# Front loads split in four, and copies of two adjacent PSUM banks in one instruction

## The diff under test

The three loads of the front become four on the same queue: up factors of round 0 (320 KB); up factors of round 1 (320 KB); down factors of round 0 with wi (576 KB); the first two rows of x with down factors of round 1 (448 KB). PSUM is allocated as four pairs of adjacent banks, in the same order of tables. One ScalarE instruction now copies the up tables 0 and 1, another 4 and 5, and one VectorE instruction 2 and 3; VectorE copies 6 and the first half of 7, ScalarE the second half of 7. Each copy of the down tables takes a pair. The pairs of round 1 follow the ReLU of rows 1 and 5; before, single copies followed rows 1, 3, 5 and 7. The counts that are waited for change with it.

```diff
--- before.py
+++ after.py
@@ -17,14 +17,14 @@
 SLOT_SEEN = EARLY
 LOADED_AHEAD = 4
 PE_LOADED_AHEAD, PE_LOADED_FROM = 12, 2
-COPY_BEHIND = (1, 3, 5, 7)
+COPY_BEHIND = (1, 5)
 FROM_PSUM = 4
 HALF = F // 2
-NEXT = F + FIRST * S + (F + D)
-COPIES_BEFORE_UP = (1, 2, 3)
-
-
-def build(nc, xt_1, xt_2, x_0, x_1, ids, up_0, up_1_down_0, wi_rows_down, wo_t, out):
+NEXT = FIRST * S + (F + D)
+COPIES_BEFORE_UP = (1, 1, 2)
+
+
+def build(nc, xt_1, xt_2, x_0, x_1, ids, up_0, up_1, down_0_wi, rows_down_1, wo_t, out):
     F32, I32 = mybir.dt.float32, mybir.dt.int32
     ALU, ACT = mybir.AluOpType, mybir.ActivationFunctionType
 
@@ -34,8 +34,8 @@
         def sb(name, shape, dt=F32):
             return ctx.enter_context(nc.sbuf_tensor(name, shape, dt))
 
-        def bank(name):
-            return ctx.enter_context(nc.psum_tensor(name, [128, 512], F32))
+        def bank_pair(name):
+            return ctx.enter_context(nc.psum_tensor(name, [128, 2, 512], F32))
 
         def sem(name):
             return ctx.enter_context(nc.semaphore(name))
@@ -46,19 +46,19 @@
         wo_sb = sb("wo_sb", [128, CH, D])
 
 
-        up0_sb = sb("up0_sb", [128, D + F])
-
-        mixed_sb = sb("mixed_sb", [128, 2 * (D + F)])
+        upf_sb = sb("upf_sb", [128, ROUNDS, D + F])
+
+        third_sb = sb("third_sb", [128, (F + D) + F])
+        wi_sb = third_sb[:, F + D:]
 
         next_sb = sb("next_sb", [128, NEXT])
-        wi_sb = next_sb[:, 0:F]
-        xt_first = next_sb[:, F:F + FIRST * S].rearrange("p (j t) -> p j t", j=FIRST)
+        xt_first = next_sb[:, 0:FIRST * S].rearrange("p (j t) -> p j t", j=FIRST)
 
         def upf(r):
-            return mixed_sb[:, 0:D + F] if r else up0_sb[:, :]
+            return upf_sb[:, r, :]
 
         def downf(r):
-            return next_sb[:, F + FIRST * S:NEXT] if r else mixed_sb[:, D + F:]
+            return next_sb[:, FIRST * S:NEXT] if r else third_sb[:, 0:F + D]
 
         def xt(j):
             return xt_first[:, j, :] if j < FIRST else xt_rest[:, j - FIRST, :]
@@ -70,11 +70,13 @@
         hidden = sb("hidden", [128, B, CH, S])
         out_sb = sb("out_sb", [128, OUT_BUFS, 2, D])
 
-        low_ps = [bank(f"low_ps{k}") for k in range(TILES)]
-        up_ps = [bank(f"up_ps{k}") for k in range(SLOTS)]
-        wi_ps = bank("wi_ps")
-
-        ids_in, next_in, wo_in = sem("ids_in"), sem("next_in"), sem("wo_in")
+
+        pairs = [bank_pair(f"pair{k}") for k in range(E // 2)]
+        up_ps = [pairs[k // 2][:, k % 2, :] for k in range(SLOTS)]
+        wi_ps = pairs[1][:, 1, :]
+        low_ps = [pairs[2 + k // 2][:, k % 2, :] for k in range(TILES)]
+
+        ids_in, third_in, next_in, wo_in = sem("ids_in"), sem("third_in"), sem("next_in"), sem("wo_in")
         upf_in = [sem(f"upf_in{r}") for r in range(ROUNDS)]
         xt_in = [sem(f"xt_in{k}") for k in range(2)]
         x_in = [sem(f"x_in{k}") for k in range(2)]
@@ -96,9 +98,10 @@
         with nc.Block() as block:
             @block.sync
             def _(sp):
-                sp.dma_start(up0_sb[:, :], up_0).then_inc(upf_in[0], 16)
-                sp.dma_start(mixed_sb[:, :], up_1_down_0).then_inc(upf_in[1], 16)
-                sp.dma_start(next_sb[:, :], wi_rows_down).then_inc(next_in, 16)
+                sp.dma_start(upf(0), up_0).then_inc(upf_in[0], 16)
+                sp.dma_start(upf(1), up_1).then_inc(upf_in[1], 16)
+                sp.dma_start(third_sb[:, :], down_0_wi).then_inc(third_in, 16)
+                sp.dma_start(next_sb[:, :], rows_down_1).then_inc(next_in, 16)
                 sp.dma_start(xt_rest[:, 0:EARLY - FIRST, :], xt_1).then_inc(xt_in[0], 16)
                 sp.dma_start(wo_sb[:, :, :], wo_t).then_inc(wo_in, 16)
                 sp.dma_start(xt_rest[:, EARLY - FIRST:, :], xt_2).then_inc(xt_in[1], 16)
@@ -125,7 +128,7 @@
                 pool.wait_ge(wo_in, 16)
                 pool.wait_ge(row_w1_made, FROM_PSUM + 1)
                 for e in range(E):
-                    pool.wait_ge(w2_copied, e + 1)
+                    pool.wait_ge(w2_copied, e // 2 + 1)
                     pool.tensor_tensor(w2[:, e, :, :].rearrange("p c d -> p (c d)"), w2_raw[:, e, :],
                                        wo_sb[:, :, :].rearrange("p c d -> p (c d)"), ALU.add).then_inc(w2_merged, 1)
 
@@ -133,33 +136,36 @@
             def _(act):
                 act.dma_start(ids_sb[:, :], ids).then_inc(ids_in, 16)
 
-                for e in (0, 2, 4, 6):
-                    act.wait_ge(w1_product, e + 1)
-                    act.activation(w1[:, e, :], table_bank(e)[:, :], ACT.Copy).then_inc(w1_copied[e // TILES], 1)
+
+                for e in (0, 4):
+                    act.wait_ge(w1_product, e + 2)
+                    act.activation(w1[:, e:e + 2, :], pairs[e // 2][:, :, :], ACT.Copy)\
+                        .then_inc(w1_copied[e // TILES], 1)
 
                 act.wait_ge(half_copied, 1)
                 act.activation(w1[:, 7, HALF:F], table_bank(7)[:, HALF:F], ACT.Copy)\
                     .then_inc(w1_copied[1], 1)
 
                 def copy_w2(e):
-                    act.wait_ge(w2_product[e // TILES], e % TILES + 1)
-                    act.activation(w2_raw[:, e, :], table_bank(e)[:, :], ACT.Copy, scale=ALPHA).then_inc(w2_copied, 1)
+                    act.wait_ge(w2_product[e // TILES], e % TILES + 2)
+                    act.activation(w2_raw[:, e:e + 2, :], pairs[e // 2][:, :, :], ACT.Copy, scale=ALPHA)\
+                        .then_inc(w2_copied, 1)
 
                 def relu(j):
                     act.wait_ge(up_product, j + 1)
                     act.activation(hidden[:, j, :, :].rearrange("p c t -> p (c t)"), up_ps[j % SLOTS][:, :],
                                    ACT.Relu).then_inc(hidden_made, 1)
 
-                for e in range(TILES):
+                for e in range(0, TILES, 2):
                     copy_w2(e)
 
-                act.wait_ge(next_in, 16)
-                act.wait_ge(w2_copied, TILES)
+                act.wait_ge(third_in, 16)
+                act.wait_ge(w2_copied, TILES // 2)
                 act.activation(wi_ps[:, :], wi_sb, ACT.Copy).then_inc(wi_copied, 1)
                 for j in range(B):
                     relu(j)
                     if j in COPY_BEHIND:
-                        copy_w2(TILES + COPY_BEHIND.index(j))
+                        copy_w2(TILES + 2 * COPY_BEHIND.index(j))
 
             @block.vector
             def _(dve):
@@ -181,7 +187,7 @@
                             in1=wi_sb[:, cols] if j < FROM_PSUM else wi_ps[:, :], op0=ALU.mult, op1=ALU.add)
 
                         if j == 0:
-                            merge.wait_op(w1_copied[1], TILES, "sem-ge")
+                            merge.wait_op(w1_copied[1], 3, "sem-ge")
                         elif j >= SLOT_SEEN:
 
                             merge.wait_op(hidden_made, j - SLOTS + 1, "sem-ge")
@@ -201,11 +207,12 @@
 
                 dve.wait_ge(ids_in, 16)
                 experts = [load_expert(j) for j in range(LOADED_AHEAD)]
-                copy_w1(1, F, w1_copied[0])
-                copy_w1(3, F, w1_copied[0])
+
+                dve.wait_ge(w1_product, TILES)
+                dve.tensor_copy(w1[:, 2:4, :], pairs[1][:, :, :]).then_inc(w1_copied[0], 1)
                 copy_w1(7, HALF, half_copied)
-                copy_w1(5, F, w1_copied[1])
-                dve.wait_ge(next_in, 16)
+                copy_w1(6, F, w1_copied[1])
+                dve.wait_ge(third_in, 16)
                 for j in range(EARLY + SLOTS):
                     make_row_w1(j)
 
@@ -282,11 +289,11 @@
                         experts.append(load_expert(j + PE_LOADED_AHEAD))
 
 
-
-                pe.wait_ge(w1_copied[0], TILES)
+                pe.wait_ge(third_in, 16)
+                pe.wait_ge(w1_copied[0], 2)
                 w2_products(0)
                 pe.wait_ge(next_in, 16)
-                pe.wait_ge(w1_copied[1], TILES)
+                pe.wait_ge(w1_copied[1], 3)
                 w2_products(1)
                 experts = []
                 for j in range(EARLY):
@@ -339,7 +346,7 @@
     x = np.asarray(x)
     up_factors = tiles(L0_cond_experts_wi_a, L0_cond_common_wi_a, L0_cond_experts_wi_b, L0_cond_common_wi_b)
     down_factors = tiles(L0_cond_experts_wo_a, L0_cond_common_wo_a, L0_cond_experts_wo_b, L0_cond_common_wo_b)
-    wi_and_rows = [np.asarray(L0_cond_wi).T, x[0:FIRST].transpose(2, 0, 1).reshape(128, -1)]
+    first_rows = x[0:FIRST].transpose(2, 0, 1).reshape(128, -1)
     arrays = {
 
         "xt_1": lay(x[FIRST:EARLY].transpose(2, 0, 1)),
@@ -348,8 +355,9 @@
         "x_1": lay(x[X_HALF:B].transpose(1, 0, 2)),
         "ids": lay(np.asarray(itok_B_0_7).reshape(1, B)),
         "up_0": lay(up_factors[0]),
-        "up_1_down_0": lay(np.concatenate([up_factors[1], down_factors[0]], 1)),
-        "wi_rows_down": lay(np.concatenate([*wi_and_rows, down_factors[1]], 1)),
+        "up_1": lay(up_factors[1]),
```

(2 more changed lines are left out.)

## The program it belongs to

```python
def _expert_lora(x, expert_ids, Wa, Wb):
    low = jnp.einsum('bsd,brd->bsr', x, Wa[expert_ids])
    return ALPHA * jnp.einsum('bsr,bor->bso', low, Wb[expert_ids])   # ALPHA = 2.0

hidden_i = jnp.einsum('bsd,fd->bsf', x, wi)
hidden_i += ALPHA * jnp.einsum('bsr,fr->bsf', jnp.einsum('bsd,rd->bsr', x, common_wi_a), common_wi_b)
hidden_i += _expert_lora(x, expert_ids, experts_wi_a, experts_wi_b)
hidden_i = jax.nn.relu(hidden_i)
hidden_o = jnp.einsum('bsf,df->bsd', hidden_i, wo)
hidden_o += ALPHA * jnp.einsum('bsr,dr->bsd', jnp.einsum('bsf,rf->bsr', hidden_i, common_wo_a), common_wo_b)
hidden_o += _expert_lora(hidden_i, expert_ids, experts_wo_a, experts_wo_b)
return x + hidden_o
```

## Baseline

| | |
|---|---|
| median of 3 runs | 70.4 us (70.02 to 70.46) |
| the profiled execution | 69.9 us, its span 68.6 us |
| TensorE matmul busy | 65.4 us, 95% of the span |
| VectorE, ScalarE, GpSimd busy | 30.1, 26.7, 10.1 us |
| chain that ended last | TensorE 94%, VectorE 2% |
| granted TensorE clock | 1.0 in every stretch |
| loads, issue to landing | 320 KB 3.2 us; 640 KB 4.3 us; 704 KB 5.5 us |

### One profiled run, no edit

How to read it: one execution, slowest core, us unless ns; L and a number is a source line. 1 busy time by engine, 2 the same in 40 slices (tenths; PEclk the granted TensorE clock), 3 DMA queues, 4 the chain that set the end, 5 groups by cost and what they waited for, 6 DMA issues and landing times.

```text
span 68.6 us, 1753 instructions
## 1 busy us (share of the span) xinstructions
PE 65.4 (95%) x599; PEld 60.9 (89%) x599; DVE 30.1 (44%) x54; ACT 26.7 (39%) x47; POOL 10.1 (15%) x12
## 2 busy tenths in 40 slices
PE   5998899999999999999999999999999999999980
PEld 2231899999999999999999999999999999999970
DVE  0006988776877571541532514505415325202040
ACT  2406899988866662303303213123033033031100
POOL 1000004999993000000000000000000000000000
PEclk9999999999999999999999999999999999999999
DMA  0999999997000000102102022022021020120222
GB/s 0 246 416 426 425 422 435 435 396 315 14 0 10 0 0 0 70 6 76 56 30 76 0 76 76 0 83 79 0 76 53 23 81 13 69 81 0 76 76 76
DMA packets 3609, 8.23 MB, mean 120 GB/s; under 512 B 402, under 2 KB 2578, under 8 KB 3346
## 3 DMA queue, kind: packets, MB, share of 16 engines
q1 hardware_dynamic: 3600, 8.13, 30.9%
q10 hardware_dynamic: 2, 0.00, 0.0%
HBM read 6.03 MB, written 2.10 MB: 118 GB/s over the span
## 4 chain that ended last, share of the span: by engine, by line
PE 94%; DVE 2%; issue 0%
PE up_ps L267 42%; PE low_ps L277 40%; PE low_ps L234 5%; PE up_ps L243 2%; DVE w L171 2%; PE up_ps L251 2%; PE low_ps L251 2%; PE up_ps L277 1%; DVE out_sb L224 0%; PE wi_ps L243 0%; PE wi_ps L251 0%
## 5 line engine op out<-in xcount | busy, mean ns | idle before, releaser
L150 ACT ACTIVATE hidden<-up_ps 128x512 f32<-128x512 f32 x32 | 19.0, 597 | 32.3 <-PE up_ps L267 32.2
L277 PE MATMUL low_ps<-w,hidden 128*128 x248 | 30.1, 275 | 0.0
L267 PE MATMUL up_ps<-xt_rest,row_w 128*128 128x128 f32 x240 | 29.2, 275 | 0.0
L277 PEld LDWEIGHTS low_ps<-w,hidden 128*128 128x128 f32 x248 | 28.9, 192 | 0.0
L267 PEld LDWEIGHTS up_ps<-xt_rest,row_w 128*128 128x128 f32 x240 | 28.0, 192 | 0.0
L178 DVE SCALAR_TENSOR_TENSOR row_w<-w,wi_ps 128x512 f32<-128x512 f32 x28 | 19.1, 684 | 3.9 <-PE up_ps L267 2.5
L198 DVE TENSOR_TENSOR out_sb<-low_ps,x_sb 128x256 f32<-128x256 f32 x15 | 6.4, 425 | 25.9 <-PE low_ps L277 25.9
L129 POOL TENSOR_TENSOR w<-w_raw,wo_sb 128x512 f32<-128x512 f32 x8 | 9.9, 1282 | 10.8 <-DVE row_w L178 10.8
L234 PE MATMUL low_ps<-const-bfloat16-1.0 128*128 128x512 bf16 x7 | 3.1, 624 | 0.8 <-PEq L355 0.8
L171 DVE COPY w<-up_ps 128x512 f32<-128x512 f32 x1 | 0.7, 692 | 5.7 <-PE wi_ps L243 5.7
L178 DVE SCALAR_TENSOR_TENSOR row_w<-w,next_sb 128x512 f32<-128x512 f32 (+1 forms) x5 | 2.8, 584 | 0.4
(11 more groups left out here) (22 smaller groups left out, 14.2 us busy)
## 6 DMA issues: line engine op xcount, KB each, us to landing
x_sb<-x SPq DMA_DIRECT2D x2, 1024.0 KB, 13.5
xt_rest<-xt SPq DMA_DIRECT2D x2, 960.0 KB, 8.3
out<-out_sb SPq DMA_DIRECT2D x15, 128.0 KB, 1.7
next_sb<-wi_rows_down SPq DMA_DIRECT2D x1, 704.0 KB, 5.5
mixed_sb<-up_down SPq DMA_DIRECT2D x1, 640.0 KB, 4.3
up_sb<-up SPq DMA_DIRECT2D x1, 320.0 KB, 3.2
wo_sb<-wo_t SPq DMA_DIRECT2D x1, 256.0 KB, 7.5
out<-out_sb SPq DMA_DIRECT2D x2, 64.0 KB, 1.5
```

Source lines behind the costliest of these rows:

```text
L150: act.activation(hidden[:, j, :, :].rearrange("p c t -> p (c t)"), up_ps[j % SLOTS][:, :], ACT.Relu).then_inc(hidden_made, 1)
L267: product = pe.matmul(up_ps[j % SLOTS][:, c * S:(c + 1) * S], row_w1[:, j % SLOTS, c * 128:(c + 1) * 128], xt(j), start=True, stop=True)
L277: product = pe.matmul(into, hidden[:, j, c, :], w2[:, bass.ds(experts[j], 1), c, :].rearrange("p e d -> p (e d)"), start=(c == 0), stop=(c ...
```

## Measured

The edit cost 0.78% of the run time.

The kernel after takes 70.83 us (median of 22 runs, 70.14 to 71.46), the kernel before 70.06 us (22 runs beside them, 69.76 to 70.70). The ratio is 1.0078, with a 95% interval of 1.0053 to 1.0104: slower by 0.8%, within 1%, and outside the range of 69.9 to 70.7 us.

The account below looks back on a forecast made before the run. TensorE, without a gap from 9.32 us to the end, was taken to bound the kernel, so only the first up product's start could move. Sum: 70.4 - 0.1 = 70.3 us, between 69.9 and 70.7.

Parts of the forecast that it names:

- both have near 1 us of slack: Front loads: the third and fourth, wanted by TensorE at about 7.0 and 8.1 us, would land near 6.1 and 7.2 us.
- a rate of 437 GB/s: Front loads: rate read in the kernel before, at which 320 KB takes 0.75 us; used to estimate the new landings.
- Copies: PSUM copies: one VectorE copy of 1024 columns takes 1.22 us instead of 1.28, a ScalarE pair 0.98 instead of 1.08.
- The 0.06 us forecast: Up table copies: the VectorE copy ends last, near 6.94 us, which gains 0.06 us on the path.
- the pair of down tables copied 0.12 us before TensorE needs it: Before the first up product: the paired down copies end at about 9.13 us, just before TensorE is free at 9.25.
- The strongest way to be slower: Two-bank copies or smaller loads cost more, down factors or their copies up to 0.8 us late: 71.2 us; slower had 0.05.
- The 5%: Whole kernel: the chance of 0.05 given to slower, beside 0.89 for within 1% and 0.06 for faster by over 1%.

## Review

### Why the prediction was wrong

The forecast was no change, 70.3 us. The kernel took 70.83 us against 70.06, ratio 1.0078 (1.0053 to 1.0104). The forecast started from 70.4 us, the median of three runs of the kernel before; against the 70.06 us of 22 runs the loss is 0.8 us at the medians, and not 0.5.

**The main cause is that the down factors now come in loads that land late.** Before, the second load of 640 KB brought the down factors of round 0 at 5.47 us, and the third, 704 KB, those of round 1 at 7.15 us; TensorE used them at 7.05 and 8.15 us. After, they come with the third and fourth load, which landed at 7.0 and 8.5 us. TensorE stood 0.9 and 0.4 us for them. The first of these waits made nothing late in the execution profiled, since the up factor products had been quick there and the first down products started at 7.03 us; the fourth load alone made the second round start at 8.59 instead of 8.15 us, and so the first up product, from which on TensorE works without a gap to the end, at 9.76 instead of 9.32 us. The third load can cost more: with the four loads put alone into the kernel before, it landed at 8.3 us in the execution profiled, and TensorE stood 1.9 us for it. That kernel's ratio was 1.0118 (1.0091 to 1.0145); with the two-bank copies alone it was 1.0004 (0.9971 to 1.0037).

**The step that failed: "both have near 1 us of slack".** It put the third and fourth load at 6.1 and 7.2 us, bytes over a rate of 437 GB/s, and set that against the 7.0 and 8.1 us at which TensorE wants them. The rate was read in the kernel before with its 704 KB load in flight. The bytes were the same, the landings were 7.0 and 8.5 us. A load is carried by 16 DMA engines, each with a share, and is complete only when the last share is in. In after the first share of the fourth load was in about 6.7 us, half of them by 7.2 us, which is the byte count's answer, and the last at 8.5 us. The forecast fits the middle share and is 1.3 us short for the one that counts; for the third load it is 0.9 us short. In before all 16 shares of the third load came within 0.42 us. The Trainium skill, "DMA: Bandwidth & Descriptors", section "Why a DMA increments its semaphore by 16 and not by 1", says that the engines finish independently and that only the full 16 means that all data landed; the spread of 1.88 us in this trace agrees.

**What makes the shares fall behind.** In the profile of after five packets of the third and fourth load took 0.5 to 1.3 us where most of their size took 0.14 to 0.18 us, and from 5.47 to 7.05 us the front ran at 329 GB/s instead of 437. What the runs rule out: the two-bank copies beside the transfer (419 GB/s and a landing at 7.25 us with them alone), issuing more loads meanwhile, as far as the fourth load goes (with the others held back until the third had landed, the fourth still came at 8.3 us and its packets stalled while nothing was issued; drawn out to 7.8 us behind the loads of before, issuing delayed none of them, the last landed at 7.2 us), and back-to-back rows in HBM (all four read from one wide array: 70.73 us, ratio 1.0084). The cut of the last 1024 KB into two loads is not it either: left whole behind two loads of 320 KB, they landed at 9.3 us and the kernel took 72.3 to 74.0 us.

What the profiles have in common is the second load: in all five with 640 KB there the shares of the last front load came within 0.42 to 1.01 us, in all six with 320 KB they spread over 1.52 to 2.75 us, and packets of 0.5 us or more that began between 3.3 and 6.2 us occur in these six, 3 to 11 in each, and only once in the others. Doubling the second load with bytes that nobody reads brought the fourth load in at 8.0 us instead of 8.5, though 320 KB more were ahead of it. Why a DMA engine stalls behind a short second load stays open: its size and the length of its rows (2.5 or 5 KB) changed together in all kernels, and one execution of each was profiled.

**Not settled: what the doubled second load gave back.** That kernel still took 70.58 us (ratio 1.0084, 1.0044 to 1.0123). In the execution profiled its loads, at 6.9 and 8.0 us, held nothing up. The first up factor products took until 6.06 us, against 5.7 in before, and at the end TensorE waited 0.18 us for the copy of two down tables, so that the first up product started at 9.82 us. So the effect of the second load's size is shown in the landings, and a time regained is shown only where the down factors of round 0 also went back into the second load: 320, 640, 384 and 320 KB took 69.98 us against 69.95 (ratio 1.0022, 0.9997 to 1.0046). Its last load came at 7.8 us, later than 7.2, but before TensorE used it at 8.0.

**Copies: right in size.** A VectorE copy of 1024 columns was put at 1.22 us and took 1.23; a ScalarE pair at 0.98 us and took 1.02. The 0.06 us forecast are too small for these runs to show. The forecast also had the pair of down tables copied 0.12 us before TensorE needs it. That margin is thin: it held in the profiles of after and of the copies alone, and not with the second load doubled, where the copy ended last.

**The strongest way to be slower was named,** that the smaller loads cost more than the rows suggest and the down factors come up to 0.8 us late. That is what happened, in part: the loads, not the copies, and 0.4 us of it in the execution profiled. The 5% that it got were for over 1%; the 0.8% measured lie within 1%, which had 89%, but outside the range of 69.9 to 70.7 us. The slack was counted from a rate, and no row of the forecast said how far the last share of a load may trail.

### What to carry to other kernels

A load that ends a chain is worth its slowest share, not its bytes over the rate; before moving data from an early load into a later one, take the landing from a trace, and leave room for the last share, which trailed the middle one by 1.3 us here. Cutting a load so that its first part arrives sooner is of use only if something waits for that part: here the second up factors came sooner (at 4.8 instead of 5.5 us), but TensorE was busy with the first ones until then, and the down factors behind them paid. An instruction that copies two banks saves one fixed part, here 0.06 us of VectorE's time, and it hands over both tables only when the second is done, which counts where the first is waited for.

### What the runs showed of the hardware that I had not expected

Larger loads are not safer by themselves: the Trainium skill, "DMA: Bandwidth & Descriptors", section "Measured (HBM→SBUF, 128 partitions, SWDGE, issued from GpSimd)", advises batches of 1 MiB or more; here a load of 1024 KB behind two of 320 KB had four of its 16 shares 1.9 us or more behind the middle one, and one of 704 KB behind 640 KB had all 16 within 0.42 us. The page's figures are of transfers issued from GpSimd and not of loads queued behind each other on SyncE, so the two don't contradict.

The same up factor products of both rounds had very different lengths from one execution to another, with a granted clock of 1.00 in every stretch. The first row is of the kernel after, the second of the kernel with the second load doubled (groups by form, first 12 us; mean ns behind the comma):

```profile
L250 PE MATMUL pair<-upf_sb 32*128 32x512 f32 x16 | 2.0, 613 | 0.2 <-DMA upf_sb<-up 0.2
```

```profile
L250 PE MATMUL pair<-upf_sb 32*128 32x512 f32 x16 | 3.1, 916 | 0.0
```

From the first of these products to the first copy it was 1.20 us in after and 2.15 us in the other; before had 1.70. That is up to 0.95 us on the chain where the copies lie on it, more than the change itself cost. Why it varies no run shows.

In the execution of 72.58 us with the four loads alone in the kernel before, TensorE stood 1.9 us for the third load, and behind it the granted clock was 0.55, for the most part the level of 1.2 GHz (stretch and length, busy us, PEclk, DMA share, GB/s):

```profile
6.00:8.31 2.31, 0.43 (x4) 0.00 (x0) 1.86 (x4) 1.94 (x5) 0.00 (x0) 1.00 0.97 340
8.31:10.30 1.99, 1.99 (x39) 1.99 (x43) 1.69 (x4) 0.01 (x1) 0.00 (x0) 0.55 0.99 408
```

The 32 down products of round 0 took from 8.31 us to about 10.3 there, against 1.17 us at the full clock, so a late load can cost more than the wait itself.
